# Eight-wide cross attention: head key rows in blocks of 32, score maxima from pairs of 32-row matmuls, and three shared score banks

## The edit

Eight rows of a head, each with its high, high and low part and one row of ones, now stand together as a block of 32 rows (row 32 j + 4 e + part). So a head's scores are a product over 32 rows. The maxima go by pairs of heads: 8 pairs by 3 pieces are 24 steps; each step has two 32-row matmuls of 100 query columns into two neighbouring banks (0 and 1, or 2 and 3), and one VectorE reduction over both. Bank 3 is no longer apart: keys, values, turned maxima, sums and broadcast take their turn in banks 4 to 6 among the `st` matmuls (`rota`), and each waits for the reader of the user three places ahead. The remainder tile `Qleft` and its work go away. The query weights are reordered on GpSimd once per layer (`Wq`), the whole of `Kcat` is set to one before its first loads, and the bias array comes in by 12 transfers where it was 1. For the mask, four rows are loaded where it was one.

```diff
-        HEAD = 9
-        KP = [3, 7, 11, 15]
-        VP = [19, 23, 27]
-        TURN = UNITS - HEAD + 3
-        ST_STEPS = 33
-        RECIP = ST_STEPS + 4
+        HEAD = 6
+        KP = [2, 4, 7, 9]
+        VP = [11, 13, 15]
+        TURN = PAIRS - HEAD + 1
+        ST_STEPS = 20
+        SUMS, BCAST = ST_STEPS + 2, ST_STEPS + 3
...
+        def rota():
+
+            users = []
+            for i in range(B + 1):
+                prep, mxs, out = i < B - 1, i < B, i >= 1
+                for s in range(PAIRS):
+                    users += [("st", i, k) for k in st_of(s) if out]
+                    users += [("key", i, KP.index(s))] if prep and s in KP else []
+                    users += [("value", i, VP.index(s))] if prep and s in VP else []
+                    users += [("turn", i, 0)] if mxs and s == TURN else []
+                    users += [("sums", i, 0)] if out and s == SUMS else []
+                    users += [("bcast", i, 0)] if out and s == BCAST else []
+            return users
...
+        def bank8(kind, i, k=0):
+            return 4 + ROTA.index((kind, i, k)) % 3
...
-            part = slice(482 * k, 482 * k + MC[k])
-            out = PS[0:tile_rows(t), u % 3, 0:MC[k]]
-            if t < QT - 1:
-                q0 = 128 * (t % 3)
-                last = pe.matmul(out, Qbd[r][:, t // 3, q0:q0 + 128], Kcat[r][:, t // 3, part], start=True, stop=True)
-            else:
-                for a in range(4):
-                    last = pe.matmul(out, Qleft[r][:, 64 * a:64 * a + 64], Kcat[r][:, a, part],
-                                     start=(a == 0), stop=(a == 3))
+            for e in range(2):
+                grp, j = pair // 2, 2 * (pair % 2) + e
+                rows = slice(32 * j, 32 * j + 32)
+                last = pe.matmul(PS[0:S, a + e, 0:MC[k]], Qbd[r][rows, grp, S * j:S * j + S],
+                                 Kcat[r][rows, grp, 482 * k:482 * k + MC[k]], start=True, stop=True)
             last.then_inc(sem("smax8"), 1)
...
-                        wait(pe, "exp8", go, k - 2)
-                        pe.matmul(PS[0:TC[c], 4 + k % 3, 0:GQ], Kcat[po][:, g, TO[c]:TO[c] + TC[c]],
+                        bank_read(pe, n, "st", i, k)
+                        pe.matmul(PS[0:TC[c], bank8("st", i, k), 0:GQ], Kcat[po][:, g, TO[c]:TO[c] + TC[c]],
...
-                for u, g, _ in units(s, gm, gp, pm, pp, prep, mxs):
-                    rows = tile_rows(u // 3)
-                    wait(dve, "smax8", g, u + 1)
-                    dve.tensor_reduce(mx8[0:rows, u // 3, u % 3:u % 3 + 1], PS[0:rows, u % 3, 0:MC[u % 3]], AX.X,
+                for v, g, _ in units(s, gm, gp, pm, pp, prep, mxs):
+                    pair, k, a = v // 3, v % 3, 2 * (v % 2)
+                    wait(dve, "smax8", g, v + 1)
+                    dve.tensor_reduce(mx8[:, 2 * pair:2 * pair + 2, k:k + 1], PS[0:S, a:a + 2, 0:MC[k]], AX.X,
                                       ALU.max).then_inc(sem("max_read8"), 1)
...
-                        sp.dma_start(Kcat[pp][32 * part:32 * part + 32, g, :].bitcast(F32), src[32 * g:32 * g + 32, :].bitcast(F32))\
+                        sp.dma_start(Kcat[pp][part:128:4, g, :].bitcast(F32), src[32 * g:32 * g + 32, :].bitcast(F32))\
...
-            sp.dma_start(bias[:, :], bias_d[:, :]).then_inc(sem("bias_in"), 16)
+            q0, q1, nsel = BI["qr0_0"], BI["qr2_3"] + 1, BI["negsel"]
+            sp.dma_start(bias[:, nsel + 1:q0], bias_d[:, nsel + 1:q0]).then_inc(sem("bias_in"), 16)
+            for part in range(4):
+                rows = slice(32 * part, 32 * part + 32)
+                sp.dma_start(bias[part:128:4, 0:nsel + 1], bias_d[rows, 0:nsel + 1]).then_inc(sem("bias_in"), 16)
+                if part < 3:
+                    sp.dma_start(bias[part:128:4, q0:q1], bias_d[rows, q0:q1]).then_inc(sem("bias_in"), 16)
+            for j in range(4):
+                sp.dma_start(bias[32 * j + 3:32 * j + 32:4, q0:q1], bias_d[96:104, q0:q1]).then_inc(sem("bias_in"), 16)
...
+                pool.tensor_copy(Wq.rearrange("p (g e a) -> p g e a", g=4, a=4),
+                                 W[:, WOFF[n]["qr"]:WOFF[n]["qr"] + 512].rearrange("p (g a e) -> p g e a", g=4, a=4))\
+                    .then_inc(sem("wq_turned"), 1)
                 for p in range(3):
+                    pool.memset(Kcat[p][:, :, :].bitcast(F32), 1.0).then_inc(sem("ones_k"), 1)
                     pool.memset(Vaug[p][:, :], 1.0).then_inc(sem("ones_v"), 1)
```

More of the change, by code:

```diff
@@ L45 @@
 TURNS = 3 * NT + 2
+PAIRS = H // 2 * len(MC)
 BIAS = ["eps", "negsel", "bo0", "b1o1", "b1o2", "l1g1", "l1b1", "l1g2", "l1b2", "l1g3", "l1b3",
@@ L127, in build @@
         osb = sb("osb", [128, GQ], F32, e8c)
-        Qleft = [sb(f"Qleft{p}", [128, 320], F32R, e8c) for p in range(3)]
         rec = sb("rec", [S, 4, 4], F32, e8c)
-        mx8 = sb("mx8", [128, QT, 3], F32, e8c)
-        nm8 = sb("nm8", [128, QT], F32, e8c)
-        nmleft = sb("nmleft", [64, 4], F32, e8c)
+        mx8 = sb("mx8", [S, H, 3], F32, e8c)
+        nm8 = sb("nm8", [S, H], F32, e8c)
+        own = sb("own", [128, 4], F32, e8c)
         nmTh8 = sb("nmTh8", [4, GQ], F32R, e8c)
@@ L135, in build @@
         PT2 = sb("PT2", [128, 2, HQ], F32, e8c)
+        Wq = PT2[:, 0, 0:512]
         e8c.close()
@@ L407, in qr_pe @@
         def qr_pe(pe, n, src, first, second):
+            pe.wait_ge(sem("wq_turned"), n + 1)
             for g in range(4):
-                dense(pe, f"qr{n}_{g}", [(wcol(n, "qr", g), src)], first=first, second=second)
+                dense(pe, f"qr{n}_{g}", [(Wq[:, 128 * g:128 * g + 128], src)], first=first, second=second)
                 prep0(pe, n, 3 + g)
@@ L448, in units @@
         def units(s, gm, gp, pm, pp, prep, mxs):
-            if s < UNITS - HEAD:
+            if s < PAIRS - HEAD:
                 return [(s + HEAD, gm, pm)] if mxs else []
[L452 to L459, removed]
-            if first:
[L461 to L465, removed]
+            return [(s + HEAD - PAIRS, gp, pp)] if prep else []
@@ new lines, in build, with bank_read @@
+        ROTA = rota()
+        def bank8(kind, i, k=0):
+            return 4 + ROTA.index((kind, i, k)) % 3
+        def bank_read(pe, n, kind, i, k=0):
+            at = ROTA.index((kind, i, k))
+            if at < 3:
+                return
+            user, j, m = ROTA[at - 3]
+            if user == "st":
+                wait(pe, "exp8", B * n + j, m + 1)
+            elif user == "key":
+                wait(pe, "kl_done", 2 + B * n + j, m + 1)
+            elif user == "value":
+                wait(pe, "v_copied", 2 + B * n + j, m + 1 + m // 2)
+            elif user == "turn":
+                wait(pe, "nm_split8", 1 + B * n + j, 1)
+            elif user == "sums":
+                wait(pe, "rec8", B * n + j, 1)
+            else:
+                wait(pe, "on8", B * n + j, 1)
@@ L466, in pe_unit8, with pe_pair8 @@
+        def pe_pair8(pe, n, v, g, r, first, second):
+            pair, k, a = v // 3, v % 3, 2 * (v % 2)
+            wait(pe, "max_read8", g, v - 1)
+            if first:
+                warm(pe, a, 14 if v == 0 else 4)
+            if second:
+                warm(pe, a, 1)
+            if v == 0:
+                wait(pe, "qbd_built", g, 4)
                 wait(pe, "kcat_loaded", g, 192)
-                if first:
-                    pe.wait_ge(sem("ones_k"), 3 * (n + 1))
-                    pe.wait_ge(sem("mx_set"), n + 1)
@@ L530, in prep0 @@
                     if j == 4:
-                        eng.wait_ge(sem("ones_v"), 3 * (n + 1))
+                        eng.wait_ge(sem("ones_v"), 3 * n + 1)
                     act_value(eng, gp, 0, j - 4, 7)
@@ L541, in pe_iter8 @@
                 wait(pe, "mrow_loaded8", go, 32)
[L542 to L563, removed]
+            for s in range(PAIRS):
+                for v, g, rv in units(s, gm, gp, pm, pp, prep, mxs):
+                    pe_pair8(pe, n, v, g, rv, i == -1, i == 0)
                 if out:
@@ L580, in pe_iter8 @@
                         pe_pv8(pe, go, po, NT - 1)
-                    if s == RECIP - 1:
+                if prep and s in KP and i >= 0:
+                    k = KP.index(s)
+                    bank_read(pe, n, "key", i, k)
+                    pe_key(pe, n, gp, k, bank8("key", i, k))
+                if prep and s in VP and i >= 0:
+                    k = VP.index(s)
+                    bank_read(pe, n, "value", i, k)
+                    pe_value(pe, n, gp, k, bank8("value", i, k))
+                if mxs and i >= 0 and s == TURN:
+                    wait(pe, "nm_ready8", gm, 1)
+                    bank_read(pe, n, "turn", i)
+                    for j in range(4):
+                        last = pe.transpose(PS[0:4, bank8("turn", i), S * j:S * j + S], nm8[:, j::4], ident[0:S, 0:S])
+                    last.then_inc(sem("nmT8"), 1)
+                if out:
+                    if s == SUMS:
+                        bank_read(pe, n, "sums", i)
```

(91 more changed lines are left out.)

20 lines of the change are left out of this document (8 added, 12 removed).

## What the kernel has to compute

```python
B, S, T, H, HD = 8, 100, 1444, 16, 8          # batches, queries, context rows, heads, head width
q = (x @ w_q + b_q).reshape(B, S, H, HD).transpose(0, 2, 1, 3)
k = (enc @ k_w + k_b).reshape(B, T, H, HD).transpose(0, 2, 1, 3)
v = (enc @ v_w + v_b).reshape(B, T, H, HD).transpose(0, 2, 1, 3)
attn = jnp.einsum('bhtd,bhsd->bhts', q, k) * HD ** -0.5
attn = jnp.where(enc_mask[:, None, None, :], -inf, attn)      # L3 alone
attn = jax.nn.softmax(attn, axis=-1)
ca = jnp.einsum('bhts,bhsd->bhtd', attn, v).transpose(0, 2, 1, 3).reshape(B, S, 128)
x = x + ca @ out_w + out_b
```

## The kernel as it stood

| what | value |
|---|---|
| time, median of 3 runs | 2268.03 us (2262.54 to 2274.07) |
| the profiled execution's own time | 2272.88 us |
| its span in the trace | 2271.1 us |
| mean granted TensorE clock | 0.965 of full |
| busy: PE, PE weight loads | 2129.2 us (94%), 1505.0 us (66%) |
| busy: DVE, ACT, POOL | 1295.3 us (57%), 1216.7 us (54%), 392.8 us (17%) |
| DVE maxima of the 8-wide scores (L669), x936 | 562.6 us busy |
| ACT exponentials of the 8-wide scores (L634), x1152 | 503.4 us busy |
| PE transposed scores (L568), x1152 | 403.4 us busy |
| PE scores for the maxima (L476), x864 | 369.4 us busy |
| share of PE in the chain that ended last | 77% |

### Profiler output for the unedited kernel

One profiled execution on the slowest core, in us unless ns is written; L12 is line 12 of the kernel. 1 busy time (PEld: TensorE's weight loads), 2 busy tenths in 40 slices (PEclk: granted clock), 3 DMA queues, 4 the chain that ended last, 5 costly groups with the idle time before them and its releaser, 6 DMA issues.

```text
span 2271.1 us, 38942 instructions
## 1 busy us (share of the span) xinstructions
PE 2129.2 (94%) x15176; PEld 1505.0 (66%) x15176; DVE 1295.3 (57%) x2372; ACT 1216.7 (54%) x3228; POOL 392.8 (17%) x340
## 2 busy tenths in 40 slices
PE   6999999899899999999999888999999888999998
PEld 4666665555677877777775566666656565666665
DVE  5676661242677777777752457666723547666651
ACT  1466564471566666666642824565650741655654
POOL 5000100031221212121101750101000562001000
PEclk9899998899999999999999989999999989999999
DMA  3324211101000000000001024223100004242210
GB/s 95 86 51 94 56 41 48 42 1 31 21 21 11 11 21 21 11 21 1 1 1 49 1 59 89 60 63 86 41 2 32 1 11 99 51 91 60 59 33 8
DMA packets 21076, 89.92 MB, mean 40 GB/s; under 512 B 5882, under 2 KB 6686, under 8 KB 20510
## 3 DMA queue, kind: packets, MB, share of 16 engines
q1 hardware_dynamic: 20638, 87.25, 15.9%
q0 software_dynamic: 256, 0.19, 0.0%
HBM read 33.33 MB, written 0.41 MB: 15 GB/s over the span
## 4 chain that ended last, share of the span: by engine, by line
PE 77%; DVE 8%; ACT 7%; issue 3%; DMA 3%; SPq 1%; POOL 1%; ACTq 0%; POOLq 0%; DVEq 0%
PE PS L568 10%; PE PS L1036 10%; PE PS L303 9%; PE PS L1024 9%; PE PS L611 9%; PE PS L1009 6%; PE PS L476 5%; DVE mx L669 4%; ACT PT L634 3%; PE PS L754 3%; PE PS L327 3%; PE PS L507 3%; PE PS L488 3%; PE PS L479 2%; PE PS L770 1%
## 5 line engine op out<-in xcount | busy, mean ns | idle before, releaser
L669 DVE TENSOR_REDUCE mx<-PS 128x1 f32<-128x482 f32 (+1 forms) x936 | 562.6, 648 | 264.5 <-PE PS L476 168.4
L634 ACT ACTIVATE PT<-PS 128x400 f32<-128x400 f32 (+1 forms) x1152 | 503.4, 517 | 336.0 <-PE PS L568 335.7
L568 PE MATMUL PS<-Qbd,Kcat 128*128 128x400 f32 (+1 forms) x1152 | 403.4, 390 | 20.4 <-ACT PT L634 17.3
L476 PE MATMUL PS<-Kcat,Qbd 128*128 128x482 f32 (+1 forms) x864 | 369.4, 444 | 18.8 <-DMA Kcat<-kl 7.1
L568 PEld LDWEIGHTS PS<-Qbd,Kcat 128*128 128x128 f32 (+1 forms) x1152 | 213.3, 187 | 159.4 <-ACT PT L634 111.6
L1083 DVE TENSOR_REDUCE mx<-PS 128x1 f32<-128x482 f32 (+3 forms) x312 | 205.3, 658 | 156.2 <-PE PS L1024 155.4
L1054 ACT ACTIVATE P<-PS,shift 128x482 f32<-128x482 f32 (+1 forms) x288 | 189.5, 658 | 80.4 <-DVE shift L1087 80.4
L611 PE MATMUL PS<-PT,Vaug 128*32 128x200 f32 (+1 forms) x4608 | 228.9, 340 | 0.0
L1061 ACT ACTIVATE Ph<-PS 128x512 fp32r<-128x512 f32 (+4 forms) x312 | 179.0, 576 | 85.0 <-PE PS L1009 84.6
L1092 DVE TENSOR_TENSOR Pl<-PS,Ph 128x512 fp32r<-128x512 f32 (+4 forms) x312 | 205.4, 660 | 9.6 <-ACT Ph L1061 9.5
L476 PEld LDWEIGHTS PS<-Kcat,Qbd 128*128 128x128 f32 x864 | 165.2, 196 | 65.0 <-issue 22.9
(11 more groups left out here) (150 smaller groups left out, 3043.5 us busy)
## 6 DMA issues: line engine op xcount, KB each, us to landing
Kcat<-kh SPq DMA_DIRECT2D x192, 180.5 KB, 3.9
Kcat<-kl SPq DMA_DIRECT2D x96, 180.5 KB, 5.2
ctxT<-in_ctxT SPq DMA_DIRECT2D x24, 541.5 KB, 4.3
raw<-in_ctxN SPq DMA_DIRECT2D x8, 576.0 KB, 3.7
raw<-in_ctxT SPq DMA_DIRECT2D x8, 541.5 KB, 4.2
WF<-in_wf SPq DMA_DIRECT2D x1, 4096.0 KB, 12.1
W<-in_w SPq DMA_DIRECT2D x1, 2688.0 KB, 10.1
W<-in_w SPq DMA_DIRECT2D x1, 1664.0 KB, 6.9
```

The costliest lines, as they stand in the source:

```text
L476: last = pe.matmul(out, Qbd[r][:, t // 3, q0:q0 + 128], Kcat[r][:, t // 3, part], start=True, stop=True)
L568: pe.matmul(PS[0:TC[c], 4 + k % 3, 0:GQ], Kcat[po][:, g, TO[c]:TO[c] + TC[c]], Qbd[po][:, g, :], start=True, stop=True).then_inc(sem("st8" ...
L634: act.activation(pt_of(c)[0:TC[c], GQ * g:GQ * (g + 1)], PS[0:TC[c], 4 + k % 3, 0:GQ], ACT.Exp, scale=S8).then_inc(sem("exp8"), 1)
L669: dve.tensor_reduce(mx8[0:rows, u // 3, u % 3:u % 3 + 1], PS[0:rows, u % 3, 0:MC[u % 3]], AX.X, ALU.max).then_inc(sem("max_read8"), 1)
```

## Expected

TensorE's order was to bound the iteration: 4.8 us saved streaming against 5 to 9 us of tile changes, some 3 hidden, and about 1 us of VectorE, given as likeliest plus 2 us, 50 over 24 iterations: 2320 us, range 2175 to 2395.

## Timing with the edit

The kernel now needs 8.5% more time.

The changed kernel took 2462.38 us (2457.19 to 2469.22) where the kernel before took 2269.15 us on the same chip: a ratio of 1.0855, with a 95% interval from 1.083 to 1.0881. It is slower by 193 us, outside the predicted range.

The account below looks back on a forecast made before the run.

Parts of the forecast that it names:

- the sum: All priced terms of an 8-wide iteration together: plus 1 to 5 us, likeliest 2, or 50 us over 24 iterations.
- TensorE's order bounds the iteration: 8-wide pipeline, 40.25 us an iteration: loads and matmuls every 0.19 us, the rest short waits for exponentials, some 4.6 us.
- Both matmuls of a pair may stream at once: Maxima: 48 matmuls took 9.6 us an iteration; 24 pairs, if both stream at once, take 4.8 us.
- Changes between tile shapes stop the loading of weights ahead: Pairs between 128-row matmuls: 0.6 to 0.8 us each for 0.4, plus 5 to 9 us an iteration, some 3 hidden.
- the 4.8 us of saved streaming: Maxima of an iteration: 4.8 us less TensorE time if both matmuls of each of 24 pairs stream at once.
- VectorE comes to 31 us an iteration: Pair reductions 26 us plus other work, about 31; under the limit except the last six steps, which lose about 1 us.
- The bias transfers cost 6 us once: Kernel start: eleven added transfers of biases, issued ahead of the context, cost an estimated 6 us once.
- The step from TensorE's time to the kernel's: From iteration to whole kernel: likeliest 2 us more an iteration, 50 us over 24 iterations, kernel predicted at 2320 us.

## Looking back

### Why the prediction was wrong in size

The direction was right, though held little likelier than not (0.52), and the size was not: it forecast 2320 us, or 50 us more, and 193 us came. The main cause of the outcome is TensorE's granted clock, and the sum had no term for it. Matmuls of the maxima over 32 rows in place of 128 let the clock fall from 2.4 to 1.2 GHz wherever little else runs: in the six last steps of every iteration and in the two iterations that open each layer. A changed iteration had a mean clock of 0.86 and took 47.49 us, against 1.00 and 40.25 us before. With the pairs over 128 rows in those places alone, the kernel took 2331.83 us in place of 2462.38; with 128 rows in all pairs, 2293.52 us. In a run with 128 rows in the opening iterations and one filling matmul ahead of each 32-row tail pair, two neighbouring iterations with the same instructions, one with the clock held and one without, took 42.55 and 46.48 us.

The 193 us, by runs that each differ from the next in the rows of some pairs alone: 38.8 us the opening iterations, 91.7 us the tail pairs, 38.3 us the other pairs at full clock, and 23.5 us (2293.52 against 2270.01 of before beside it) everything else. The first two are the clock's for the most part; the six tail pairs' own tile changes are in the 91.7 us and were not measured apart, but at the net price of the 18 others they would be 6 x 0.09 us an iteration, an estimate.

Point by point:

- TensorE's order bounds the iteration. Right outside the tail: it was busy for 46.17 of 47.49 us. In the tail VectorE was busy for 4.97 of 5 us and TensorE for 4.08, and that the pairs' reductions set the pace there had been foreseen.
- Both matmuls of a pair may stream at once. Right: 0.46 us for the two, against 0.38 us for one of 128 rows.
- Changes between tile shapes stop the loading of weights ahead, for 5 to 9 us an iteration, of which 3 us were to be hidden in waits for the exponentials, with 2 us as the likeliest in the sum. The mechanism was right, and what the sum kept of it nearly so: 18 pairs cost 1.63 us net at full clock, 0.09 us each. The size of 5 to 9 us was too high: the gaps are there, 0.23 and 0.27 us, but the second matmul of a pair is nearly free, and the weight loads of the transposed scores waited 66.1 us for the exponentials, where it was 111.6.
- The sum of 1 to 5 us an iteration does not follow from its own terms. 5 to 9 us, less 3 hidden, plus 1 of VectorE, are 3 to 7; with the 4.8 us of saved streaming taken off besides, -1.8 to 2.2. That its likeliest 2 us lie near what was measured at full clock is in part luck.
- VectorE comes to 31 us an iteration and loses about 1 us in the last six steps. It was busy 30.61 us. With 128 rows an iteration was 0.24 us longer than before, net of all that changed in it; what the tail of paired reductions lost was not measured apart.
- The bias transfers cost 6 us once. The first maxima began at 40.03 us in place of 36.02, so the start lost 4 us in all, with the setup of the keys and the query weights in it.
- The step from TensorE's time to the kernel's: all prices were taken from rows at a granted clock of 1.00, and the sum took for granted that it stays there. It is the step that failed, and most of 130.5 of the 193 us hangs on it: with the 128-row form in the tails and openings the kernel was 62 us slower than before, not far from the 50 forecast. The rows of before had a warning. The two opening iterations carry filling matmuls whose results nobody reads, and even so the clock was at 0.64 from 62 to 72 us, where TensorE waited 2.35 us for the low part of the keys and was busy for 6.90 of 10 us. A change that takes work off the array where it is thin has to be priced at both levels.

```profile
62.00:72.00 10.00, 6.90 (x25) 4.65 (x24) 6.47 (x13) 0.00 (x0) 0.00 (x0) 0.64 0.40 89
```

The Trainium skill, "TensorE: Matmul & The Clock Gate", section "Part 1: The HAM clock gate", says that the clock's gate follows how busy the engine has been. By the profile's busy time alone the trace does not agree. With the six 32-row tail pairs issued twice, TensorE was busy for 5.00 and then 4.73 of 5 us, and the clock fell in the second stretch; with 128-row pairs it was busy for 4.71 of 5 us in the tail and the clock stayed at 1.00. Once the clock had fallen in the changed kernel's opening, 10.00 of 10 us busy did not bring it back from 0.50. The ends of matmuls are modelled, so this holds for the busy row and not for every cycle. Here the measurement decides: what the engine's busy row shows was not enough to keep the clock.

Left open: the 23.5 us that the change costs even with 128-row pairs. Some 4 us lie in the start, and the openings of the three 8-wide layers are longer than before by 1.3, 2.5 and 5.9 us (79.1 against 77.8, 79.3 against 76.8, and 86.5 against 80.6 us, between the first build of queries and the one of the first full iteration); no run took these apart. Open too is whether the 32 rows lose the clock by themselves: with 32-row pairs there are always tile changes, and no run has the one without the other.

### What to carry to other kernels

Packing small matmuls into row tiles lets two pass at once (0.46 us for a pair here), but where the rest is thin it can cost the clock of what follows, here some 13 us at half speed in every iteration; read the granted clock of the thinnest stretch first, and price the change at half clock there. The full-row form with zeros kept the clock and cost next to nothing here: 40.49 us an iteration, against 40.25 before, and 42.12 with most pairs over 32 rows at full clock. A group of 32-row matmuls among 128-row ones had about 0.25 us of stopped loads on either side, so few long groups should be better than many short ones; that last step is argued from the gaps and was not tried.

### What the runs showed that was not expected

- A TensorE that shows as busy without a gap can stay at 1.2 GHz: in the changed kernel's first opening it was busy for 5.00 of every 5 us from 55 to 80 us, and the clock stayed at 0.50 from 50 to 100 us, with 32-row pairs, filling matmuls and the projections of keys and values.
- In these runs the clock, once lost, was harder to get back than to keep. With four fillers of 128 rows ahead of each pair it stood at 0.50 from 45 to 130 us in the first layer's opening, which took 131 us, and the third layer's took 138 us at a mean of 0.63; in the second layer's opening the same instructions kept 1.00 throughout and took 90.8 us. The same fillers in the tails, where the clock stood at its upper level, held it there. This fits the spread of that kernel's executions, 2466.93 to 2513.86 us, with a mean clock of 0.955 in the shortest and 0.935 in the longest; only one of them has a trace.
- One filler of 128x112 ahead of each tail pair is on the edge: of the first four full iterations two kept the clock and took about 42.6 us, and two lost it and took about 46.6.
- Streaming time alone did not decide it: 32-row pairs issued twice took 0.69 us in the tail, 128-row pairs 0.60 to 0.68, and the clock behind the tail was 0.50 with the first and 1.00 with the second.
